# Two pieces of a two-layer kernel reordered: the keys' first rows prepared in the last steps of the MLP, and the router's products placed between wider products

### Which function is being tuned?

```python
x = x + attention(_layernorm(x), ...)                       # L0_attn
h = _layernorm(x)
z = h @ ternary_quant(W_syn).T + b_syn                      # L0_ffn
thresh = top_k(z, 102)[0][:, -1:]
hidden = where(z >= thresh, relu(z), 0.0)
x = x + layernorm(h + hidden @ ternary_quant(W_out).T + b_out, gamma, beta)
h = _layernorm(x)                                           # L1_attn, S = 1024 per batch
q, k, v = relu(h @ Wq), relu(h @ Wk), h @ Wv
kv = einsum('bhsd,bhse->bhde', k, v);  key_sum = k.sum(axis=2)
out = einsum('bhsd,bhde->bhse', q, kv) / clip(einsum('bhsd,bhd->bhs', q, key_sum), 1e-6, None)
x = x + out @ Wo + bo
h = _layernorm(x)                                           # L1_ffn
p = softmax(h @ wr.T);  gates = the two largest of p, divided by their sum
y = silu(silu(h @ w1.T) @ w3.T) @ w2.T
x = x + zeros.at[experts].add(gates * y)                    # rows 0 to 7 of the result
```

### What was edited?

The MLP's last three steps take over the front of the key stage: the norms, the high and low parts and the transposes of chunks 0 and 1, the load and split of the first block of key weights, and the key products of tiles 0 and 1, followed by 14 products whose result is not used. For this, `z` of chunks 0 and 1, the prepared rows and the weights share one memory area (`room`). In the key stage's first unit the work on chunks 2 and 3 is cut into pieces, one a tile: variance, norm, transposes. In the routed stage the 24 products of the first layer of chunks 0 and 1 stand between the router's products of the 12 tiles of chunks 0 to 2, two ahead of each tile.

```diff
 # MLP, VectorE, in the loop over steps s; leave = s - 3, count = s - 1
+    if leave == d.NC - 1:
+        key_var(1)
+        key_normal(0)
...
+    if leave == d.NC - 1:
+        output(TPC * leave)
+        key_normal(1)
+        key_rows()
+        output(TPC * leave + 1)
+        key_low(0)
...
+    if count == d.NC - 1:
+        key_var(0)
...
+    if leave == d.NC - 1:
+        key_low(1)
+def key_var(c):
+    dve.wait_ge(x_ok, c + 1)
+    norm_var(nc, link, kw[c], [X[:, TPC * c + j, :] for j in range(TPC)])
+def key_normal(c):
+    norm_rstd(nc, dve, link, kw[c], 1)
+    for j in range(TPC):
+        ins = norm_apply(nc, kw[c], j, key_xn[c][:, j, :], X[:, TPC * c + j, :])
+    ins.then_inc(kxn_ok, 1)
+def key_rows():
+    dve.wait_ge(kxk_h, 1)
+    nc.vector.tensor_tensor(kf.xk[1][:, 0:TPC, :], key_xn[0], as_f32(kf.xk[0][:, 0:TPC, :]),
+                            ALU.subtract).then_inc(kxk_l, 1)
+def key_low(c):
+    for k in range(d.KT):
+        dve.wait_ge(k_hi_ok, d.KT * c + k + 1)
+        nc.vector.tensor_tensor(turned_rows(d, keep, 1, k, c * d.CH, d.CH),
+                                ps_z[:, c, k * d.CH:(k + 1) * d.CH],
+                                as_f32(turned_rows(d, keep, 0, k, c * d.CH, d.CH)),
+                                ALU.subtract).then_inc(k_lo_ok, 1)
 # MLP, TensorE
     reduce(TPC * leave + 1)
+    if leave == d.NC - 1:
+        key_turn(0)                  # 8 transposes
     reduce(TPC * leave + 2)
+    if leave == d.NC - 1:
+        key_turn(1)
     reduce(TPC * leave + 3)
...
+pe.wait_ge(kw_l, 1)
+pe.wait_ge(k_lo_ok, d.KT)
+for i in range(2):
+    key_products(nc, d, keep, ps_z[:, 0, i * d.CH:(i + 1) * d.CH], i, kf.w_hi, kf.w_lo)
+pe.wait_ge(k_lo_ok, d.KT * kf.CHUNKS)
+for _ in range(14):
+    nc.tensor.matmul(ps_z[:, 1, 0:d.E], ident[:], wp[:, 1, :], start=True, stop=True)
 # key stage, VectorE (ScalarE and TensorE have the same places)
-PREP = {1: 2, 3: 3}
+ROWS_AT = 0
+VAR_AT, NORMAL_AT, TURN_AT = {1: 2, 4: 3}, {2: 2, 5: 3}, {3: 2, 6: 3}
-var(0)
-var(1)
-normal(0)
-split(0, 0)
-for c in range(NP):
-    prepare(c)
-    if c + 1 < NP:
-        normal(c + 1)
...
-    if u == 0 and t + 1 in PREP:
-        var(PREP[t + 1])
-    if u == 0 and t in PREP:
-        normal(PREP[t])
-        prepare(PREP[t])
+    if u == 0 and t == ROWS_AT:
+        low_rows(NP - 1)
+    if u == 0 and t in VAR_AT:
+        var(VAR_AT[t])
+    if u == 0 and t in NORMAL_AT:
+        normal(NORMAL_AT[t])
+    if u == 0 and t in TURN_AT:
+        prepare(TURN_AT[t])
 # routed stage, TensorE
 def route(c):
     for j in range(TPC):
         t = TPC * c + j
+        for _ in range(2 if c < LAST else 0):
+            next(wide, None)
         ...
+wide = itertools.chain(layer1_terms(0), layer1_terms(1))
 for c in range(LAST):
     route(c)
 turn_last()
-layer1(0)
 route(LAST)
 for c in range(d.NC):
-    if c + 1 < d.NC:
+    if 2 <= c + 1 < d.NC:
         layer1(c + 1)
     layer2(c)
```

More of the change, by code:

```diff
@@ L691, in _, with __init__, place, turned_rows @@
                                                 ALU.mult).then_inc(m_rd, 1)
+        assert max(st.sems) - min(st.sems) + 1 == len(st.sems)
+        keep["used"] = range(min(st.sems), max(st.sems) + 1)
+class KeyFront:
+    CHUNKS = 2
+    def __init__(self, nc, d, ctx, at):
+        def place(name, room, first, shape, dt=F32):
+            return nc.alloc_sbuf_tensor_at("kf_" + name, shape, dt, offset=at[room] + 4 * first)
+        blk, rows, half = d.KT * d.CH, self.CHUNKS * d.TPC * d.E, self.CHUNKS * d.CH
+        second = d.TPC * d.N
+        self.half = half
+        self.z = [place(f"z{c}", "room", c * second, [P, d.TPC, d.N]) for c in range(self.CHUNKS)]
+        self.xk = [place(f"xk{i}", "room", i * rows, [P, self.CHUNKS * d.TPC, d.E], F32R) for i in range(2)]
+        self.w_raw = place("w_raw", "room", second, [P, blk])
+        self.w_hi, self.w_lo = (place(f"w{i}", "room", second + i * blk, [P, blk], F32R) for i in (1, 2))
+        self.xn = place("xn", "room", second + 3 * blk, [P, d.TPC, d.E])
+        self.xt = [place(f"xt{i}", "AO", i * d.KT * half, [P, d.KT, half], F32R) for i in range(2)]
+        self.ps = ctx.enter_context(nc.psum_tensor("kf_ps", [P, 2, d.N], F32))
+def turned_rows(d, keep, part, k, first, n):
+    kf = keep["kf"]
+    if first + n <= kf.half:
+        return kf.xt[part][:, k, first:first + n]
+    return keep["xt"][part][:, k, first - kf.half:first - kf.half + n]
+def key_products(nc, d, keep, out, tile, w_hi, w_lo):
+    for k in range(d.KT):
+        wk = slice(k * d.CH, (k + 1) * d.CH)
+        ins = mm_split(nc, out, turned_rows(d, keep, 0, k, tile * P, P), turned_rows(d, keep, 1, k, tile * P, P),
+                       w_hi[:, wk], w_lo[:, wk], k == 0, k == d.KT - 1)
+    return ins
 def stage_mlp(nc, d, io, keep):
@@ L711, in stage_mlp @@
         XN = st.sb("xn", [P, d.NT, d.E])
-        Z = st.sb("z", [P, d.NT, d.N])
+        kf = keep["kf"]
+        ZC = kf.z + [st.sb(f"z{c}", [P, d.TPC, d.N]) for c in range(len(kf.z), d.NC)]
         ws_t = st.sb("ws_t", [P, d.KT * d.N], F32R)
@@ L748, in stage_mlp @@
         ps_p = st.ps("ps_p", [P, 2, d.CH])
-        ps_z = st.ps("ps_z", [P, 2, d.N])
+        ps_z = kf.ps
+        kw = [NormWork(st, TPC, f"k{c}") for c in range(kf.CHUNKS)]
+        key_xn = [below[:, 0, :].rearrange("p (j e) -> p j e", e=d.E), kf.xn[:]]
+        kw_in, kw_h, kw_l, kxn_ok, kt_ps, kxk_h, k_hi_ok, k_lo_ok, kxk_l = (
+            st.sem(n) for n in ("kw_in", "kw_h", "kw_l", "kxn_ok", "kt_ps", "kxk_h", "k_hi_ok", "k_lo_ok", "kxk_l"))
         w_in = [st.sem(f"w_in{i}") for i in range(3)]
@@ L785, in _ @@
             def _(sp):
+                sp.sem_clear(keep["used"])
                 sp.dma_start(wp[:], io["L0_attn_W_proj"].rearrange("(k p) n -> p k n", p=P)).then_inc(w_in[0], 16)
@@ L1012, in _ @@
                         link(spread(TPC * enter + 1))
-                    if leave is not None and enter is None:
+                    if leave == d.NC - 1:
[4 more added lines that the diff above has]
+                        key_low(0)
+                    elif leave is not None and enter is None:
                         output(TPC * leave)
@@ L1125, in _ @@
                             .then_inc(zroot, 1)
+                    if count == d.NC - 1:
+                        norm_root(nc, act, kw[0], 1)
+                    if leave == d.NC - 1:
+                        norm_root(nc, act, kw[1], 1)
+                        act.wait_ge(kxn_ok, 1)
+                        nc.scalar.activation(kf.xk[0][:, 0:TPC, :], key_xn[0], ACT.Copy).then_inc(kxk_h, 1)
+                        for c in range(kf.CHUNKS):
+                            for k in range(d.KT):
+                                act.wait_ge(kt_ps, d.KT * c + k + 1)
+                                nc.scalar.activation(turned_rows(d, keep, 0, k, c * d.CH, d.CH),
+                                                     ps_z[:, c, k * d.CH:(k + 1) * d.CH], ACT.Copy)\
+                                    .then_inc(k_hi_ok, 1)
                     if leave is not None:
                         norm_root(nc, act, w2, leave + 1)
+                    if leave == kf.CHUNKS - 1:
+                        act.wait_ge(kw_in, 16)
+                        nc.scalar.activation(kf.w_hi[:], kf.w_raw[:], ACT.Copy).then_inc(kw_h, 1)
             @block.tensor
@@ L1241, in keep_busy, with key_turn @@
                         nc.tensor.matmul(dst[:, 0:d.E], ident[:], wp[:, 1, :], start=True, stop=True)
+                def key_turn(c):
+                    pe.wait_ge(kxn_ok, c + 1)
+                    pe.wait_ge(ring_rd, len(ring) - 1 + c)
+                    for k in range(d.KT):
+                        for j in range(TPC):
+                            ins = nc.tensor.transpose(ps_z[:, c, k * d.CH + j * P:k * d.CH + (j + 1) * P],
+                                                      key_xn[c][:, j, k * P:(k + 1) * P], ident[:])
+                        ins.then_inc(kt_ps, 1)
                 attended(0)
@@ L1281, in _, with general_threshold @@
                         any_row(settles, 0 if leave is None else TPC * leave + (2 if enter is None else TPC))
-def general_threshold(nc, dve, first, end, Z, work, top, thr, keep):
-    with dve.Fori(first, end) as t:
+                pe.wait_ge(kw_l, 1)
[5 more added lines that the diff above has]
+                    nc.tensor.matmul(ps_z[:, 1, 0:d.E], ident[:], wp[:, 1, :], start=True, stop=True)
+def general_threshold(nc, dve, tiles, Z, work, top, thr, keep):
+    with dve.Fori(0, tiles) as t:
         dve.drain()
@@ L1307, in stage_keys @@
         X, ident = keep["X"], keep["ident"]
-        xt_hi, xt_lo, M, ksum, wq_raw = (keep[n] for n in ("xt_hi", "xt_lo", "M", "ksum", "wq_raw"))
+        kf, M, ksum, wq_raw = (keep[n] for n in ("kf", "M", "ksum", "wq_raw"))
         NI = d.INNER // d.CH
@@ L1364, in _ @@
                     .then_inc(bo_in, 16)
-                for i in range(3 * NI):
+                for i in range(1, 3 * NI):
```

(65 more changed lines are left out.)

170 lines of the change are left out of this document (82 added, 88 removed).

### What does the profiler show before the change?

The page is one execution under the profiler, slowest core; times in us unless marked ns, Lnnn a source line. Parts: engine busy times, 40 slices in busy tenths (PEclk is TensorE's granted clock), DMA queues, the critical chain, the costliest instruction groups (busy, mean ns, idle before and its releaser), DMA issues. The chain is left out here.

```text
span 1243.3 us, 18349 instructions
## 1 busy us (share of the span) xinstructions
PE 1090.3 (88%) x7006; PEld 754.3 (61%) x7006; DVE 908.9 (73%) x1699; ACT 629.1 (51%) x1098; POOL 217.8 (18%) x172
## 2 busy tenths in 40 slices
PE   2969999999999878777868569999997899999998
PEld 2823333333333347656757457888886789889986
DVE  7778999999999424689888576555553788897833
ACT  2526878788787852876631133333333433433324
POOL 6004400000000001000033204000000744654400
PEclk9969999999999989998988769999999899999979
DMA  2871133033120010000000111101100100000010
GB/s 93 201 240 31 23 53 52 3 52 52 24 31 3 1 39 1 1 1 1 1 1 1 34 56 34 30 22 35 35 1 15 45 1 1 2 1 1 2 64 6
DMA packets 24850, 40.02 MB, mean 32 GB/s; under 512 B 3116, under 2 KB 12344, under 8 KB 24760
## 3 DMA queue, kind: packets, MB, share of 16 engines
q1 hardware_dynamic: 24760, 38.82, 13.0%
HBM read 28.06 MB, written 10.49 MB: 31 GB/s over the span
## 5 line engine op out<-in xcount | busy, mean ns | idle before, releaser
L667 DVE TENSOR_REDUCE att_mx<-att_ps_m 128x2 f32<-128x1024 f32 x256 | 311.0, 1225 | 23.8 <-PE att_ps_m L561 20.2
L650 ACT ACTIVATE att_prob<-att_ps_s 128x512 f32<-128x512 f32 x512 | 278.2, 596 | 79.3 <-PE att_ps_s L589 66.6
L605 PE MATMUL att_ps_o<-att_prob,v_rows 128*32 128x256 f32 (+1 forms) x1920 | 159.4, 405 | 0.0
L1767 POOL TENSOR_TENSOR qry_prod<-qry_qr,lin_ksum 128x512 f32<-128x512 f32 x64 | 93.8, 1466 | 306.5 <-ACT qry_qr L1888 306.5
L589 PE MATMUL att_ps_s<-qst,kst 50*128 50x512 f32 x512 | 128.1, 496 | 13.6 <-ACT att_prob L650 12.6
L589 PEld LDWEIGHTS att_ps_s<-qst,kst 50*128 50x128 f32 x512 | 48.2, 183 | 126.9 <-ACT att_prob L650 117.2
L561 PE MATMUL att_ps_m<-kst,qst 48*128 48x512 f32 x512 | 110.0, 424 | 9.0 <-DVE att_mx L667 7.2
L1888 ACT ACTIVATE qry_qr<-qry_ps_q 128x512 f32<-128x512 f32 x64 | 38.3, 598 | 131.0 <-PE qry_ps_q L152 114.6
L1468 DVE SCALAR_TENSOR_TENSOR key_k_lo<-key_ps_k,key_k_hi 128x512 fp32r<-128x512 f32 x64 | 44.2, 690 | 67.8 <-ACT key_k_hi L1548 67.3
L605 PEld LDWEIGHTS att_ps_o<-att_prob,v_rows 128*32 128x32 f32 x1920 | 38.2, 108 | 84.5 <-ACT att_prob L650 71.4
L1068 ACT ACTIVATE mlp_junk<-mlp_z,mlp_nlev 128x1024 bf16<-128x1024 f32 x64 | 72.7, 1139 | 23.0 <-DVE mlp_nlev L904 21.5
(11 more groups left out here) (364 smaller groups left out, 2448.2 us busy)
## 6 DMA issues: line engine op xcount, KB each, us to landing
qst<-qk_parts SPq DMA_DIRECT2D x48, 128.0 KB, 4.3
kst<-qk_parts SPq DMA_DIRECT2D x48, 128.0 KB, 6.8
qk_parts<-att_out SPq DMA_DIRECT2D x16, 256.0 KB, 5.5
qk_parts<-qk_lo SPq DMA_DIRECT2D x16, 256.0 KB, 5.7
residual<-L_attn_x SPq DMA_DIRECT2D x4, 512.0 KB, 6.0
lin_wq_raw<-L_attn_Wk SPq DMA_DIRECT2D x4, 512.0 KB, 3.6
lin_wq_raw<-L_attn_Wv SPq DMA_DIRECT2D x4, 512.0 KB, 3.6
lin_wq_raw<-L_attn_Wq SPq DMA_DIRECT2D x4, 512.0 KB, 5.8
```

Of the source, the lines that this page charges most:

```text
L605: ins = nc.tensor.matmul(ps_o[32 * h:32 * h + 32, cols], vall[:, NS * b + s, h0 + h, :], prob[:, u % PR, h, cols], start=s == 0, stop=s == ...
L650: nc.scalar.activation(prob[:, u % PR, 2 * j + r, :], ps_s[:, (n + r) % BANKS, :], ACT.Exp).then_inc(exp_ok, 1)
L667: nc.vector.reduce_max(mx[:, v % 2, :, m], ps_m[:, n % 2], AX.X).then_inc(m_rd, 1)
L1767: nc.gpsimd.tensor_tensor(prod[:, u % 2, :], qr[:, u % 2, :], ksum[:, b, cols(n)], ALU.mult).then_inc(pr_ok, 1)
```

### What were the times without the change?

| | before |
|---|---|
| median of 3 runs | 1247.23 us (1247.14 to 1247.43) |
| the profiled execution: time, span | 1245.16 us, 1243.3 us |
| TensorE busy (share of span) | 1090.3 us (88%) |
| VectorE busy | 908.9 us (73%) |
| ScalarE busy | 629.1 us (51%) |
| GpSimd busy | 217.8 us (18%) |
| mean granted TensorE clock | 0.942 of full speed |

### What happened to the run time?

The edit saved 1.3% of the run time.

| | before | after |
|---|---|---|
| median | 1247.18 us (1245.55 to 1247.43) | 1231.12 us (1228.95 to 1232.36) |
| ratio | | 0.9872, 95% interval 0.9858 to 0.9887 |
| span of the profiled execution | 1243.3 us | 1227.1 us |
| mean granted clock | 0.942 | 0.958 |

The kernel became 16.1 us faster, inside the range of 1218 to 1234; 21.7 us had been forecast. From here on times are those of the profiled executions, whose spans differ by 16.2 us. The two strips of the page of after, to be read against those of before: slice 23 (30.7 us wide now, 31.1 before) holds the end of the MLP and the start of the keys, where before it held the start of the keys alone; its clock, 6 tenths before, is 9 tenths now.

A forecast was written before the change was run, and what follows sets the result against it. Between MLP and keys a serial chain, not an engine, was taken to bound the kernel. Gains of 16.7 us (front), 4 us (first unit) and 1.3 us (routed stage) sum to 22 us: 1225.5 us, between 1218 and 1234.

The forecast's parts named there:

- Front off the chain: Between MLP and keys: most of the front moves into the last MLP step, first relu at 712 us, 16.7 us gained.
- the MLP end 2 us later: End of the MLP: 16 transposes added on TensorE, about 2 us, put it at about 711.5 us.
- The first unit: Key stage, first relu to first block mask: VectorE bounds it with 28 to 32 us of work, about 38 us, 4 gained.
- The routed stage: Chunk 1's first layer leaves the stretch, next layer waits for VectorE's low part behind the softmax: 1.3 us gained.
- VectorE's added work: Last MLP step: the front adds some 10.6 us on VectorE, mostly in its gaps of about 3 us ahead of each output.
- way to slower: Front in series in MLP (10.6 us), first unit at half clock (4), router's products lose clock (8): 1251 us; slower 0.04.

### Why was the prediction right, and where its sizes were off?

The main cause of the 16.1 us is the place of the keys' front, which is the norms, splits and transposes of chunks 0 and 1 and the key products of the first two tiles. It now stands between the output products of the MLP's last step, where VectorE had waited 2.5 to 3 us ahead of each output, and no longer behind the MLP's last sum. Between the first hidden row of the MLP and the first relu of a key tile the kernel needs 144.5 us instead of 158.1. With the same work put behind the last sum the stretch was 156.5 us. With the router's order of before in both, the kernel took 1244.0 us with the front behind the last sum and 1232.4 us with it ahead: 11.7 us for the place alone (10.4 us when each is set against the kernel before on its own chip). Loading the weights early, which the kernel with the front behind the sum keeps, is thus a small part of the gain.

- **Front off the chain, 16.7 us forecast, 14.6 measured** (first relu at 728.8 before, 714.1 after). The forecast had the MLP end 2 us later, for the 16 transposes that were added to TensorE. This is the term that was most off: from the first hidden row to the last sum the stretch grew by 5.7 us (137.3 to 143.0), of which 1.1 us are masked by an earlier start of the MLP. The transposes took 2.1 us, as forecast. The rest came from VectorE's operations, which the prediction took at the durations they have when GpSimd is idle. In the trace GpSimd was at work: a 4-column operation took 2.27 us instead of 0.17, and the norm of chunk 0 took 3.04 us instead of 1.38, so TensorE waited 1.67 us. With the weights' low part formed on VectorE and that norm put before GpSimd's work, 3.2 us came back (143.0 to 139.8). The Trainium skill, SBUF — State Buffer, section "Who interferes with whom", says that VectorE and GpSimd share one pair of ports as an exclusive lock, which concerns VectorE's two-input operations and its fast modes; the trace agrees: two two-input steps on 4 columns ahead of the norm took 0.56 and 0.64 us instead of 0.16, while the statistics, with one input, kept 1.40 us. Whether the one-input operation that took 2.27 us ran in such a fast mode no run here shows.
- **The first unit, 4 us in the sum, 3.7 measured** (42.6 us from the first relu to the block mask before, about 38 forecast, 39.0 after). That preparing chunks 2 and 3 in pieces shortens it was right: with each in one go, at the earlier places of the kernel before, the same stretch took 44.4 us and the kernel 5.7 us more; whether the cut or the later place does it was not told apart. The warm clock was worth little here: without the 14 extra products the stretch took 39.8 us. VectorE's work was 31.7 us, where 28 to 32 had been forecast, but it does not bound the whole unit as the forecast had it: from 738 us on TensorE was busy all 15.1 us and VectorE 11.0.
- **The routed stage, 1.3 us forecast, 0.3 measured** (56.3 us before, 56.0 after). The forecast had the softmax start 2 us earlier and the next layer wait for the low part behind it. The softmax came 1.4 us earlier within the stage (20.0 us from its start instead of 21.4), and the layer began 5.45 us behind it in both kernels. But the clock had fallen to half 1.9 us before the softmax, in the narrow router products of chunk 3, and stayed there through the wait of 5.49 us, so the layer's first 12 products took 2.7 us instead of 1.6 and 36.0 us were left instead of 34.9. The wait had been forecast, the clock behind it not. With the old order put back the median was 1.2 us higher, which does not stand clear of the spread.
- **Not in the sum:** 2.4 us lost behind the keys. At the end of the key stage the clock fell 2 us earlier in its last products (0.41 us each instead of 0.28), and from the last mask to the first relu of a query it was 0.8 us longer. The query stage takes 213.0 us from its first to its last relu, 211.5 before. All seven profiles with the new layout of the memory show 212.9 to 213.0 us, so it is no spread between executions; that the layout is the cause is not shown, as no run put it back.

Worked out: 1.1 us ahead at the MLP's start, 13.6 gained up to the first relu, 3.7 in the first unit, 0.8 and 1.6 lost behind it, 0.3 gained in the routed stage: 16.3 us against 16.2 in the spans, the rest being rounding. Against the forecast the three terms fell short by 2.1, 0.3 and 1.0 us, and 2.4 us were lost that it did not count: no errors cancelled each other, and the time lies in the range because the range was wide enough for them all.

Two figures of the prediction do not follow from rows: VectorE's added work, put at 10.6 us, comes to about 12 us by the same operations in the kernel before; and the 18.6 us from which its way to slower starts are no sum of its terms. From its 16.7 us the losses that it takes off there (10.6, 4 and 8 us) would have come to 5.9 us lost instead of 4. That way to slower, with the front in series in the MLP, the first unit at half clock and the mixed router products at half clock, did not happen. The last of the three did occur in a run: with the front behind the last sum the profiled execution lost 12 us in the routed stage, and eight of ten executions took 1252.7 us or more.

### What carries over to other kernels?

Work at the head of a stage that depends on early data only can be put into the waits of the stage before; its price is to be taken with the other engines' work in view: under a busy GpSimd VectorE's statistics kept their time here, a norm took 2.2 times its time, two-input steps on 4 columns some four times and one 4-column operation 13 times, so such work is better put where GpSimd rests. In a stage that no engine bounds by much, preparing the next data in pieces, and later, can be worth more than a warm clock, as in this first unit (5.4 us of the stretch against 0.8). A reordering that is to keep the clock up should be looked at in several variants of the kernel: the same products kept it in one and lost it in another.

### What did the runs show of the hardware that was not expected?

- The same mix of two wide products (512 columns) and six narrow ones (8 columns) ran at full granted clock in the changed kernel (1.00 from 1171 to 1189 us; the softmax came 20.0 us after the stage's start). With the front behind the MLP's last sum it ran at half clock after some 3 us (0.50 from 1186 us on, the softmax after 31.8 us), with the same instructions in the routed stage and in the query stage ahead of it. TensorE was busy in nearly all of the mix in both. What decides between the two was not found.
- The query stage became 1.5 us longer with the same instructions on operands at other places in memory: a block of 12 products of 256 columns takes 1.49 us where it took 1.46, and the row tiles follow each other 0.1 us later each. That the places are the cause, and which operand's, was not tried.
- A GpSimd subtraction of 1024 columns held a VectorE operation of 4 columns for its whole length (2.27 us beside 2.33).
